# Integer weights added to minus eights by converting transfers, in an adaLN, attention and expert kernel

## The chip, the cores and the metric

The kernel runs on one core of a Trainium2 chip. The metric is the device time of one execution in microseconds (us), from the first to the last instruction with what lies around them. Two executions of the kernel before took 1765.98 and 1769.20 us (median 1767.59).

## The reference, cut to what matters

Thirty-two sequences of 64 tokens with 1024 features (2048 tokens) go through four stages.

1. A matrix chosen per sequence (64x64) mixes the tokens.
2. Attention with 32 query heads and 8 key and value heads of 128. All four weight matrices are stored as int32 numbers from 0 to 15 with one scale per 128 rows and column, and are used as
```
w = (qw.astype(jnp.float32) - ZERO) * jnp.repeat(scales, GS, axis=0)   # ZERO = 8, GS = 128
return x @ w
```
Queries and keys are rotated (rope), scores are masked causally, a softmax follows, and the output projection is of the same integer kind.
3. A GELU layer and a second projection with weights chosen per sequence.
4. A router over 8 experts (best two), a base matrix 1024x1024 and low-rank expert matrices, and a residual sum.

## The kernel before, in words

**Tiling.** Tokens go in four chunks of 512, and heads in eight groups g: one key head, four query heads and one value head, called units 0 (key), 1 to 4 (queries) and 5 (values). A step is one pair (g, c) of group and chunk. In step (g, c) the kernel works out the attention of (g, c), the projections of the next pair (called `ahead`), and the output projection of the pair before (called `out4`). There are 32 steps, the last one a special case, between a first part (stage 1 and the first projections) and a last part (stages 3 and 4).

**A quantum.** Each 128 rows of a weight have a scale of their own, so a projection is built as eight quanta: a quantum is two f16 matmuls of 512 columns (high and low half of the activations) into one PSUM bank. Between two quanta of a unit the bank is multiplied by the ratio of two scales, in place (`rescale`, `rescale_out` for the output projection, which has 8 tiles t of four quanta each). The matmul of the next quantum then adds on top. Units 0 and 3, 1 and 4, 2 and 5 share one bank each, and the output tiles alternate between two banks ("lanes"). A step has 48 quanta of units and 32 of the output, and 66 rescales between them: 59 on ScalarE (ACT) and 7 on VectorE (DVE).

**The order.** Every engine works through a list of its own written out by hand (`step` exists for SyncE, VectorE, ScalarE and TensorE), and semaphores tie the lists. So an engine whose next instruction is not ready stands still, whatever is ready behind it. After the eighth quantum of a unit VectorE forms two rope products (`rope_cos`, `rope_sin`). SyncE (SP) then swaps the halves of the second one by two transfers (`swap`), and VectorE adds them (`rope_add`).

**The integers.** Group 0's unit weights are loaded before the steps and converted by ScalarE (`first_int`, L1310). For groups 1 to 7 SP loads pieces of 256 KB int32 into two staging tiles (`load_int`, L393) and VectorE subtracts 8 and writes f16 (`int_piece`, L872): 12 pieces a group, eight of them in step c = 2 and four in c = 3. The output weights of each group come in eight such pieces in step c = 0 (`load_wo` L374, `wo_piece` L880). Each piece waits for its transfer, and for the last use of the weight that it overwrites. TensorE waits for `int_ready` or `wo_ready` before the first quantum that needs a piece. The scales of the next output weights are ready when VectorE has run `out_ratios` at the very end of its list of step c = 0 (L647), and ScalarE's first `rescale_out` of step c = 1 waits for that.

GpSimd (POOL) does little: memsets and a few reductions over partitions (L550), and in the last group 32 small transfers chosen by index (L567).

Of the kernel before, what the change touches and what calls it, by code (L numbers as in the profile page):

```python
# [10 lines left out]
REP = NH // NKV  # L11
# [41 lines left out]
def build(nc, x, cond_rep, ids_rep, seq_rep, len_rep, cond_w, s_q, s_q_cols, s_o_cols, s_k, s_v, s_o, q_q, q_k, q_v, q_o,  # L53
# [8 lines left out]
    with ctx:  # L62
# [6 lines left out]
        def sem(name):  # L69
# [16 lines left out]
        int_even = sb("int_even", [P, CH], i32)  # L86
        int_stage = [int_even[:, :], wts[:, V_END:STAGE_END].bitcast(i32)]
        spare = wts[:, CB_END:].bitcast(f32)
        wo_stage = [spare[:, CH * n:CH * (n + 1)].bitcast(i32).rearrange("p (h n) -> p h n", h=REP) for n in range(2)]
# [7 lines left out]
        int_late = work[:, 0:1024].bitcast(i32).rearrange("p (s n) -> p s n", s=2)  # L97
# [28 lines left out]
        sidx = int_even[0:1, 0:B]  # L126
# [20 lines left out]
                   wo_ready o_raw_in o_step o_ready y_zero tr_done x1_added  # L147
# [9 lines left out]
        int_in = [sem("int_in0"), sem("int_in1")]  # L157
        wo_in = [sem("wo_in0"), sem("wo_in1")]
# [159 lines left out]

        def first_int_place(p):

            return int_first[:, p, :] if p < 8 else int_stage[p % 2] if p < 10 else int_late[:, p - 10, :]
# [33 lines left out]
        def _(sp):  # L355
# [18 lines left out]
            def load_wo(g, t):  # L374

                src = q_o[ds(g * (REP * HD), REP * HD), P * t:P * (t + 1)].rearrange("(h p) n -> p h n", p=P)
                need(sp, S["wo_ready"], g * KT + (t - 1))
                sp.dma_start(wo_stage[t % 2], src).then_inc(wo_in[t % 2], 16)
# [14 lines left out]
            def load_int(g, p):  # L393

                src = int_source(g, p)
                sp.wait_ge(S["int_ready"], g * INT_PIECES + (p - 1))
                sp.dma_start(int_stage[p % 2].rearrange("p (k n) -> p k n", k=4), src).then_inc(int_in[p % 2], 16)
# [28 lines left out]
            load_wo(0, 0)  # L426
            load_wo(0, 1)
# [22 lines left out]
            def loads(p4, n):  # L450

                g, c = p4
                if c == 0 and n < 3:
                    load_wo(g, 2 * n + 2)
                    load_wo(g, 2 * n + 3)
                elif g + 1 == NKV:
                    last_loads(c, n)
                elif c == 0:
                    load_wo(g + 1, 0)
                    load_wo(g + 1, 1)  # L460
                elif c == 1:
                    if n == 0:
                        load_scales(g + 1)
                        load_out_scales(g + 1)
                    elif n == 1:
                        load_int(g + 1, 0)
                        load_int(g + 1, 1)
                elif c == 2:
                    load_int(g + 1, 2 * n + 2)
                    load_int(g + 1, 2 * n + 3)  # L470
                elif n == 0:
                    load_int(g + 1, 10)
                    load_int(g + 1, 11)

            def last_loads(c, n):

                if (c, n) == (0, 3):
                    sp.dma_start(a_raw.rearrange("p (k n) -> p k n", k=KT), a_t.rearrange("(k p) n -> p k n", p=P)).then_inc(S["a_in"], 16)
                if (c, n) == (1, 0):
                    sp.wait_ge(S["int_ready"], INT_PIECES * NKV)  # L480
# [64 lines left out]
        def _(gp):  # L545
            gp.memset(wc, 0.0).then_inc(S["wc_zero"], 1)

# [11 lines left out]
            over_partitions("stat_wb", 1, T_WB, T_WB + 1, "top_wb")  # L559
            over_partitions("stat_c2", 1, T_A, T_W2 + 1, "top_c2")  # L560
            over_partitions("stat_c2", 1, T_WS, T_BS + 1, "top_c2")
# [23 lines left out]
        def _(dve):  # L585
# [286 lines left out]
            def int_piece(g, p):  # L872

                u, half = p // 2, p % 2
                dve.wait_ge(int_in[p % 2], 16 * NI * g + 16 * (p // 2 + 1 - NI))
                dve.wait_ge(u_done[u], KT * NC * g + (4 * half + 4 - KT))
                dve.tensor_scalar(w_int[:, u, 4 * half:4 * half + 4, :].rearrange("p k n -> p (k n)"), int_stage[p % 2], -8.0, None,
                                  ALU.add).then_inc(S["int_ready"], 1)

            def wo_piece(g, t):  # L880

                dve.wait_ge(wo_in[t % 2], 16 * CT * g + 16 * (t // 2 + 1))
                need(dve, o_done[t % 2], upto((g, -1), CT * REP, REP * (t // 2) + REP))
                dve.tensor_scalar(w_out[:, :, P * t:P * (t + 1)], wo_stage[t % 2], -8.0, None, ALU.add).then_inc(S["wo_ready"], 1)

# [120 lines left out]
            def step(p4, ahead, out4, between, pieces):  # L1006

                rope_cos(p4, 4)
                rope_sin(p4, 4)
                soft_mask(p4, 0)  # L1010
                if out4:
                    rescale_out(out4, 1, 1)
                soft_max(p4, 0)
                between("rope", 4)
                if out4:
                    rescale_out(out4, 1, 2)
                rope_add(p4, 4)
                if out4:
                    add_out(out4, 0)
                rope_high(p4, 4)  # L1020
                if out4:
                    add_out(out4, 1)
                soft_shift(p4, 0)
                rope_split(p4, 4)
                rescale(ahead, 1, 3)
                rope_cos(ahead, 0)
                rope_sin(ahead, 0)
                soft_norm(p4, 0)
                soft_mask(p4, 1)
                soft_max(p4, 1)  # L1030
                rope_add(ahead, 0)
                if out4:
                    add_out(out4, 2)
                rescale(ahead, 2, 5)
                if out4:
                    add_out(out4, 3)
                rope_cos(ahead, 1)
                rope_sin(ahead, 1)
                pieces(4)
                rope_high(ahead, 0)  # L1040
                soft_shift(p4, 1)
                rope_split(ahead, 0)
                pt_copy(p4, 0)
                rope_cos(ahead, 2)
                rope_add(ahead, 1)
                pieces(0)
                rope_sin(ahead, 2)
                rope_high(ahead, 1)
                soft_norm(p4, 1)
                rope_split(ahead, 1)  # L1050
                rescale(ahead, 4, 2)
                if out4:
                    add_out(out4, 4)
                pieces(1)
                if out4:
                    add_out(out4, 5)
                rope_add(ahead, 2)
                rescale(ahead, 4, 3)
                rope_cos(ahead, 3)
                rope_sin(ahead, 3)  # L1060
                if out4:
                    rescale_out(out4, 7, 0)
                ctx_lo(p4, 0)
                pt_copy(p4, 1)
                rope_high(ahead, 2)
                pieces(2)
                rope_split(ahead, 2)
                between("rope", 1)
                rope_add(ahead, 3)
                if out4:  # L1070
                    add_out(out4, 6)
                between("rope", 2)
                between("rope", 3)
                v_drain(ahead)
                ctx_lo(p4, 1)
# [3 lines left out]
                pieces(3)  # L1079
# [48 lines left out]
            def group(g, first=False, last=False):  # L1128
# [20 lines left out]
                def int_pieces(i):  # L1149
# [995 lines left out]
```

## Time and profile before

| | |
|---|---|
| two executions | 1765.98 and 1769.20 us, median 1767.59 |
| profiled execution | 1768.48 us, its span 1766.8 us |
| busy in the span | TensorE 1669.2, VectorE 1501.2, ScalarE 1409.9, GpSimd 77.3 us |
| mean granted TensorE clock | 0.986 |
| DMA, share of 16 engines' span | 24.3% in SP's queue |
| chain that ended last | TensorE 54%, VectorE 28%, DMA 7%, ScalarE 3% |

Busy time is what an engine's instructions cover. TensorE's matmuls overlap each other and their ends are modelled, so its 94% doesn't say that no time is left there. The steps cover about 100 to 1378 us of the span.

### The profile page before, as it was taken

How to read it: one execution, taken by the hardware profiler on the slowest of the kernel's cores; microseconds unless marked ns; L12 is line 12 of the kernel's file. 1: busy time of each engine (PE TensorE's matmuls, PEld its weight loads, DVE VectorE, ACT ScalarE, POOL GpSimd, SP SyncE). 2: the span in 40 equal slices, each digit the busy share in tenths (PEclk: the TensorE clock that was granted, in tenths of full speed). 3: DMA queues.
4: the chain of work that ended last, by engine and by line, in shares of the span. 5: the costliest groups of instructions: out<-in, count | busy, mean ns of one | idle time of the engine just before them, and what ended most of it. 6: DMA issues, size and time to landing. Idle time of an engine off the chain costs nothing.

```text
span 1766.8 us, 29933 instructions
## 1 busy us (share of the span) xinstructions
PE 1669.2 (94%) x10838; PEld 808.8 (46%) x10838; DVE 1501.2 (85%) x2616; ACT 1409.9 (80%) x2399; POOL 77.3 (4%) x83
## 2 busy tenths in 40 slices
PE   5779999999999999999999999999999778999989
PEld 4534444444444444444444444444444334555544
DVE  5889999899989898999999898989998788776632
ACT  3769999999999999999999999999999675343410
POOL 0200000000000000000000000000003001111100
PEclk8899999999999999999999999999999989999999
DMA  6442222221312132222223121213134210100001
GB/s 216 147 108 71 62 58 67 61 78 43 81 47 79 47 84 56 78 60 67 66 55 84 44 78 48 79 44 95 45 90 126 97 58 32 73 37 25 37 25 48
DMA packets 133491, 123.51 MB, mean 70 GB/s; under 512 B 16604, under 2 KB 105060, under 8 KB 133348
## 3 DMA queue, kind: packets, MB, share of 16 engines
q1 hardware_dynamic: 131684, 120.43, 24.3%
q8 instruction: 88, 1.44, 0.3%
q0 software_dynamic: 1024, 1.05, 0.2%
q14 instruction: 55, 0.45, 0.1%
q10 hardware_dynamic: 640, 0.13, 0.0%
HBM read 72.29 MB, written 8.39 MB: 46 GB/s over the span
## 4 chain that ended last, share of the span: by engine, by line
PE 54%; DVE 28%; DMA 7%; issue 6%; ACT 3%; SPq 2%; DVEq 0%; POOL 0%; ACTq 0%; POOLq 0%
PE pj L1651 7%; PE pj L1653 6%; PE sa L2011 5%; PE sbk L2011 4%; DMA src<-work 4%; DVE y L844 4%; PE ex L1651 4%; PE sa L1711 4%; PE sbk L1711 4%; PE sbk L1713 3%; PE sa L1713 3%; PE ex L1653 3%; DVE work L774 3%; DVE work L763 2%; PE cx L1695 2%
## 5 line engine op out<-in xcount | busy, mean ns | idle before, releaser
L1344 ACT ACTIVATE pj<-pj,ratio 128x512 f32<-128x512 f32 x803 | 532.5, 683 | 48.2 <-PE pj L1653 44.0
L1651 PE MATMUL pj<-hid,wts 128*128 128x512 f16 x1024 | 392.0, 383 | 20.6 <-DVE src L780 6.7
L1653 PE MATMUL pj<-hid,wts 128*128 128x512 f16 x1024 | 389.9, 381 | 0.0
L1344 ACT ACTIVATE ex<-ex,ratio 128x512 f32<-128x512 f32 x417 | 282.4, 677 | 14.6 <-PE ex L1653 9.2
L1353 ACT ACTIVATE sbk<-sbk,wts 128x512 f32<-128x512 f32 x384 | 260.7, 679 | 13.2 <-PE sbk L1713 8.3
L1353 ACT ACTIVATE sa<-sa,wts 128x512 f32<-128x512 f32 x294 | 203.3, 691 | 6.9 <-PE sa L1713 6.1
L1651 PE MATMUL ex<-hid,wts 128*128 128x512 f16 x512 | 196.3, 383 | 12.5 <-DVE src L780 7.4
L1651 PEld LDWEIGHTS pj<-hid,wts 128*128 128x128 f16 x1024 | 99.4, 97 | 214.3 <-ACT pj L1344 132.4
L1653 PE MATMUL ex<-hid,wts 128*128 128x512 f16 x512 | 194.6, 380 | 0.0
L1653 PEld LDWEIGHTS pj<-hid,wts 128*128 128x128 f16 x1024 | 100.6, 98 | 64.7 <-issue 0.3
L816 DVE TENSOR_TENSOR work<-work,src 128x512 f32<-128x512 f32 x160 | 109.4, 684 | 17.9 <-DMA src<-work 14.5
L1711 PE MATMUL sbk<-wts 128*128 128x512 f16 x256 | 97.8, 382 | 7.1 <-ACT sbk L1353 5.8
L1711 PE MATMUL sa<-cb,wts 128*128 128x512 f16 x256 | 98.1, 383 | 5.8 <-DVE y L844 3.5
L1711 PE MATMUL sbk<-cb,wts 128*128 128x512 f16 x256 | 98.1, 383 | 5.6 <-ACT sbk L1353 4.0
L1651 PEld LDWEIGHTS ex<-hid,wts 128*128 128x128 f16 x512 | 49.7, 97 | 112.5 <-ACT ex L1344 56.4
L869 DVE TENSOR_SCALAR sa<-sa,wts 128x512 f32<-128x512 f32 x90 | 67.8, 753 | 39.3 <-PE sa L1713 38.8
L1711 PE MATMUL sa<-wts 128*128 128x512 f16 x256 | 98.2, 384 | 2.3 <-DVE sa L869 2.0
L844 DVE SCALAR_TENSOR_TENSOR y<-sa,wts,y 128x512 f32<-128x512 f32 x128 | 95.0, 742 | 4.1 <-PE sa L1713 4.1
L1713 PE MATMUL sa<-wts 128*128 128x512 f16 x256 | 98.0, 383 | 0.0
L844 DVE SCALAR_TENSOR_TENSOR y<-sbk,wts,y 128x512 f32<-128x512 f32 x128 | 95.2, 743 | 3.1 <-PE sbk L1713 2.5
L1713 PE MATMUL sa<-cb,wts 128*128 128x512 f16 x256 | 97.8, 382 | 0.0
L1713 PE MATMUL sbk<-cb,wts 128*128 128x512 f16 x256 | 97.8, 382 | 0.0
(254 smaller groups left out, 2965.2 us busy)
## 6 DMA issues: line engine op xcount, KB each, us to landing
src<-work SPq DMA_DIRECT2D x312, 128.0 KB, 2.3
wts<-qo_d SPq DMA_DIRECT2D x64, 256.0 KB, 3.1
y<-x_d SPq DMA_DIRECT2D x7, 2048.0 KB, 8.2
wts<-qq_d SPq DMA_DIRECT2D x35, 256.0 KB, 3.6
int_even<-qq_d SPq DMA_DIRECT2D x29, 256.0 KB, 2.8
out_d<-y SPq DMA_DIRECT2D x11, 512.0 KB, 2.6
hid<-wb_d SPq DMA_DIRECT2D x4, 1024.0 KB, 7.7
work<-wb_d SPq DMA_DIRECT2D x6, 512.0 KB, 4.3
```

The lines of the kernel that those rows point to most:

```text
L763: dve.scalar_tensor_tensor(out=rope_sum_of(u), in0=src, scalar=ratio[:, last:last + 1], in1=tables(cos_t, CB), op0=ALU.mult, op1=ALU.mult)
L774: dve.scalar_tensor_tensor(out=b, in0=src, scalar=ratio[:, last:last + 1], in1=tables(sin_t, CB), op0=ALU.mult, op1=ALU.mult).then_inc(S[" ...
L816: dve.tensor_tensor(ra[:, u % 2, :], ra[:, u % 2, :], turned_b[:, :], ALU.add).then_inc(S["rope_sum"], 1)
L844: dve.scalar_tensor_tensor(out=dst, in0=out_bank[t % 2][:, :], scalar=o_last[:, at:at + 1], in1=dst, op0=ALU.mult, op1=ALU.add).then_inc(y ...
L869: dve.tensor_scalar(out_bank[t % 2][:, :], out_bank[t % 2][:, :], o_ratio[:, REP * t + h:REP * t + h + 1], None, ALU.mult).then_inc(o_scal ...
L1344: act.activation(unit_bank[u][:, :], unit_bank[u][:, :], ACT.Copy, scale=ratio[:, KT * u + j:KT * u + j + 1]).then_inc(u_scaled[u], 1)
L1353: act.activation(out_bank[t % 2][:, :], out_bank[t % 2][:, :], ACT.Copy, scale=o_ratio[:, REP * t + h:REP * t + h + 1]).then_inc(o_scaled[ ...
L1651: mm(bank[:, :], w_int[:, u, j, :], hid[:, 0, j, CH * c:CH * (c + 1)], start=j == 0, stop=False, skip_group_check=True)
L1653: mm(bank[:, :], w_int[:, u, j, :], hid[:, 1, j, CH * c:CH * (c + 1)], start=False, stop=True, skip_group_check=True).then_inc(u_done[u], 1)
L1711: mm(out_bank[lane][:, :], w_out[:, h, P * t:P * (t + 1)], cbs[c % 2][:, 0, h, :], start=h == 0, stop=False, skip_group_check=True)
L1713: mm(out_bank[lane][:, :], w_out[:, h, P * t:P * (t + 1)], cbs[c % 2][:, 1, h, :], start=False, stop=True, skip_group_check=True).then_inc ...
L2011: mm(base_bank[n % 2][:, :], xpart(c, lx)[:, k, P * i:P * (i + 1)], wb16[lw][:, k, n0:n0 + 512], start=(k == 0 and (lx, lw) == (0, 0)), st ...
```

## The change: what it does

No integer weight of groups 1 to 7 and no output weight passes VectorE any more. A tile `minus8` (128x1024 f16, filled with -8 by GpSimd at the start) is copied over a weight by a transfer of SP (`fill`), as soon as the last use of that weight is over. Then GpSimd issues a transfer that reads the int32 numbers from HBM, converts them to f16 and adds them to what lies there (`accum_op=ALU.add`). Fills and adds count on two alternating semaphores each, and at most two of either are under way. A unit takes one fill of 256 KB and two adds of 256 KB int32; the output weights of a group take four fills of 256 KB and four adds of 512 KB. TensorE waits for the adds (`w_in`) ahead of the first quantum of a unit or of a pair of output tiles. Three of GpSimd's reductions of group 0 now stand between its transfers.

The lists of a step on VectorE, ScalarE, TensorE and SP are written in new orders. VectorE now does nine of the 66 rescales of a step and ScalarE 57. On SP the fills stand among the swaps. The first part, the last step and the last part keep their orders. Two staging tiles go, and the scratch memory for transfers issued by GpSimd doubles to 2048 bytes.

```diff
+        minus8 = wts[:, CB_END:CB_END + KT * P]
...
+        def wait_turn(engine, semaphores, turn):
+            engine.wait_ge(semaphores[turn % 2], 16 * (turn // 2 + 1))
...
-            def load_wo(g, t):
...
+            def fill(dst, turn, shape, **sizes):
+                if turn >= 2:
+                    wait_turn(sp, w_filled, turn - 2)
+                sp.dma_start(dst, minus8.rearrange(shape, **sizes)).then_inc(w_filled[turn % 2], 16)
+            def fill_wo(g, n):
+                for lane in range(2):
+                    need(sp, o_done[lane], upto((g, -1), CT * REP, REP * n + REP))
...
+                fill(w_out[:, :, 2 * P * n:2 * P * (n + 1)], wo_turn(g, n), "p (h n) -> p h n", h=REP)
...
-            def load_int(g, p):
...
+            def fill_unit(g, u):
+                sp.wait_ge(u_done[u], KT * NC * g)
+                fill(w_int[:, u, :, :], unit_turn(g, u), "p (k n) -> p k n", k=KT)
...
             def loads(p4, n):
                 g, c = p4
...
+                if c == 0:
+                    fill_wo(g, n)
...
                 elif c == 2:
...
+                    fill_unit(g + 1, n)
+                elif c == 3 and n == 0:
+                    fill_unit(g + 1, 4)
+                    fill_unit(g + 1, 5)
...
             def step(p4, ahead):
                 swap(p4, 4)
+                loads(p4, 0)
                 swap(ahead, 0)
+                loads(p4, 1)
                 swap(ahead, 1)
-                loads(p4, 0)
                 swap(ahead, 2)
-                loads(p4, 1)
+                loads(p4, 2)
                 swap(ahead, 3)
-                loads(p4, 2)
                 loads(p4, 3)
...
+            gp.memset(minus8, -8.0).then_inc(S["minus8_made"], 1)
...
+            def add_integers(dst, src, load):
+                if load >= 2:
+                    wait_turn(gp, w_in, load - 2)
+                gp.dma_start(dst, src, accum_op=ALU.add).then_inc(w_in[load % 2], 16)
+            def add_unit(g, u):
...
+                wait_turn(gp, w_filled, unit_turn(g, u))
+                for half in range(2):
...
+                    add_integers(w_int[:, u, 4 * half:4 * half + 4, :], src[rows].rearrange("(k p) n -> p k n", p=P), unit_load(g, u, half))
...
+            for g in range(NKV):
+                for n in range(CT):
+                    add_wo(g, n)
+                if g == 0:
+                    over_partitions("stat_wb", 1, T_WB, T_WB + 1, "top_wb")
+                if g + 1 < NKV:
+                    for u in range(NU - 1):
+                        add_unit(g + 1, u)
...
-            def int_piece(g, p):
...
-            def wo_piece(g, t):
...
             def quantum(p4, u, j):
...
-                if j % 4 == 0:
-                    pe.wait_ge(S["int_ready"], INT_PIECES * g + (2 * u + j // 4 + 1))
+                if g == 0:
+                    if j % 4 == 0:
+                        pe.wait_ge(S["int_ready"], 2 * u + j // 4 + 1)
+                elif j == 0:
+                    for half in range(2):
+                        wait_turn(pe, w_in, unit_load(g, u, half))
```

VectorE's rescales in a step are now `rescale(ahead, u, j)` for (u, j) = (2, 1), (1, 1), (0, 6), (2, 6), (5, 2), (5, 5), (4, 5) and `rescale_out(out4, t, h)` for (1, 0), (2, 2). Before they were (1, 3), (2, 5), (4, 2), (4, 3) and (1, 1), (1, 2), (7, 0).

## Rows read from the trace of the kernel before

**Rows 1.** Stretches: from:to length, busy us (instructions) by engine, clock, DMA share, GB/s
```profile
264.60:1378.10 1113.50, 1102.60 (x6809) 514.09 (x6808) 1027.85 (x1833) 1053.35 (x1810) 20.67 (x33) 1.00 0.26 68
...
179.70:222.50 42.80, 40.91 (x253) 18.88 (x252) 41.76 (x77) 39.03 (x68) 0.35 (x1) 1.00 0.26 69
...
428.80:469.40 40.60, 40.55 (x253) 19.14 (x252) 37.88 (x68) 38.89 (x67) 0.00 (x0) 1.00 0.27 72
469.40:510.80 41.40, 40.96 (x254) 18.95 (x253) 37.13 (x64) 39.00 (x68) 0.00 (x0) 1.00 0.23 59
510.80:551.80 41.00, 40.70 (x254) 19.16 (x253) 38.07 (x74) 38.98 (x67) 0.00 (x0) 1.00 0.27 71
551.80:593.30 41.50, 40.97 (x253) 18.85 (x252) 39.10 (x71) 39.13 (x67) 0.00 (x0) 1.00 0.23 58
```

**Rows 2.** Waits of TensorE's weight loads, 264.6 to 1378.1: total us, times, longest
```profile
PEld pj L1651 <- ACT pj L1344: 104.8, 364, 0.5
...
PEld sa L1711 <- DVE sa L869: 4.9, 14, 0.7
```

**Rows 3.** Timeline of TensorE: start us, us, engine, line, operation, out<-in, count
```profile
484.04 0.86 PE L1673 MATMUL tp<-kb,qb 128*128 128x64 f16 x24
...
490.86 0.60 PE L1685 MATMUL tp<-small,work 128*128 128x128 f32 x4
...
494.41 1.16 PE L1695 MATMUL cx<-pt,vb 64*128 64x128 f32 x16
...
513.52 0.38 PE L1711 MATMUL sa<-wts 128*128 128x512 f16 x1
...
514.81 0.39 PE L1651 MATMUL pj<-hid,wts 128*128 128x512 f16 x1
```

**Rows 4.** Waits of ScalarE and VectorE, 264.6 to 1378.1: total us, times, longest
```profile
ACT sbk L1353 <- DVE wts L657: 4.3, 7, 0.6
...
DVE wts L877 <- DMA wts<-qv_d: 2.1, 6, 0.5
```

**Rows 5.** Groups by line: shapes xcount | busy us, mean ns | idle before
```profile
L763 DVE SCALAR_TENSOR_TENSOR work<-pj,ratio,cos_t 128x512 f32<-128x512 f32 x128 | 94.9, 741 | 0.1
...
L884 DVE TENSOR_SCALAR wts<-wts 128x512 f16<-128x512 int32 x64 | 24.3, 418 | 0.7 <-DMA wts<-qo_d 0.6
...
L877 DVE TENSOR_SCALAR wts<-wts 128x512 f16<-128x512 int32 x42 | 17.6, 420 | 2.7 <-DMA wts<-qv_d 2.4 <-DMA wts<-qq_d 0.3
L877 DVE TENSOR_SCALAR wts<-int_even 128x512 f16<-128x512 int32 x42 | 17.6, 419 | 2.2 <-DMA int_even<-qv_d 2.2
```

**Rows 6.** Timeline of ScalarE, two rescales one after the other
```profile
600.14 0.65 ACT L1353 ACTIVATE sbk<-sbk,wts 128x512 f32<-128x512 f32 x1
600.71 0.66 ACT L1344 ACTIVATE pj<-pj,ratio 128x512 f32<-128x512 f32 x1
```

**Rows 7.** DMA issues by tile: queue, count, KB each, median us from issue to landing
```profile
src<-work SPq DMA_DIRECT2D x312, 128.0 KB, 2.3
wts<-qo_d SPq DMA_DIRECT2D x64, 256.0 KB, 3.1
...
work<-wse_d POOLq DMA_DIRECT2D x32, 32.0 KB, 2.3
```

**Rows 8.** Issuing instructions of two lines: ns min/median/max, first and last start us
```profile
L447 SPq DMA_DIRECT2D src<-work x156: 482/483/551, 103.1 to 1379.7; - x156
...
L567 POOL DMA_DIRECT2D work<-wse_d x32: 518/518/848, 1320.0 to 1365.4; - x32
```

**Rows 9.** Timelines of VectorE and GpSimd beside each other, at two places
```profile
77.17 4.63 DVE L809 CAST qb<-work 128x512 f16<-128x512 f32 x1
...
74.49 7.03 POOL L558 MEMSET y<- 128x4096 f32 x2
...
1330.00 0.41 DVE L809 CAST qb<-work 128x512 f16<-128x512 f32 x1
...
1329.99 0.53 POOL L567 DMA_DIRECT2D work<-wse_d  x1 [0.85 <-issue]
```

More of the change, by code:

```diff
@@ L1004, in base_add, with step @@
                                          op0=ALU.mult, op1=ALU.add).then_inc(S["result"], 1)
-            def step(p4, ahead, out4, between, pieces):
+            def step(p4, ahead, out4, between):
                 rope_cos(p4, 4)
                 rope_sin(p4, 4)
+                if out4:
+                    rescale_out(out4, 1, 0)
                 soft_mask(p4, 0)
-                if out4:
-                    rescale_out(out4, 1, 1)
+                rescale(ahead, 2, 1)
                 soft_max(p4, 0)
[L1014 to L1017, printed above, removed]
+                rescale(ahead, 1, 1)
+                soft_shift(p4, 0)
@@ L1018, in step @@
                 if out4:
                     add_out(out4, 0)
+                between("rope", 4)
+                rope_add(p4, 4)
                 rope_high(p4, 4)
+                rescale(ahead, 0, 6)
                 if out4:
                     add_out(out4, 1)
-                soft_shift(p4, 0)
                 rope_split(p4, 4)
-                rescale(ahead, 1, 3)
                 rope_cos(ahead, 0)
                 rope_sin(ahead, 0)
+                if out4:
+                    rescale_out(out4, 2, 2)
@@ L1040, in step @@
                 rope_high(ahead, 0)
+                between("rope", 1)
+                rescale(ahead, 2, 6)
+                soft_max(p4, 1)
+                rope_split(ahead, 0)
+                rope_add(ahead, 1)
+                rope_cos(ahead, 2)
+                rope_sin(ahead, 2)
                 soft_shift(p4, 1)
-                rope_split(ahead, 0)
+                if out4:
+                    add_out(out4, 5)
+                rope_high(ahead, 1)
                 pt_copy(p4, 0)
-                rope_cos(ahead, 2)
@@ L1045, in step @@
[L1045 to L1048, printed above, removed]
+                rope_split(ahead, 1)
                 soft_norm(p4, 1)
-                rope_split(ahead, 1)
-                rescale(ahead, 4, 2)
+                rescale(ahead, 5, 2)
                 if out4:
                     add_out(out4, 4)
-                pieces(1)
-                if out4:
-                    add_out(out4, 5)
                 rope_add(ahead, 2)
-                rescale(ahead, 4, 3)
@@ L1059, in step @@
                 rope_cos(ahead, 3)
+                ctx_lo(p4, 0)
                 rope_sin(ahead, 3)
-                if out4:
-                    rescale_out(out4, 7, 0)
-                ctx_lo(p4, 0)
                 pt_copy(p4, 1)
                 rope_high(ahead, 2)
-                pieces(2)
+                rescale(ahead, 5, 5)
                 rope_split(ahead, 2)
-                between("rope", 1)
+                between("rope", 2)
+                between("rope", 3)
+                rescale(ahead, 4, 5)
@@ L1078, in step @@
                 rope_split(ahead, 3)
-                pieces(3)
                 between("end", 0)
@@ L1200, in group @@
                     else:
-                        step((g, c), (g, c + 1) if c + 1 < NC else (g + 1, 0), None if first and c == 0 else (g, c - 1), between, pieces)
+                        step((g, c), (g, c + 1) if c + 1 < NC else (g + 1, 0), None if first and c == 0 else (g, c - 1), between)
             def first_rope(u):
@@ L1388, in step @@
                 if out4:
-                    rescale_out(out4, 1, 0)
-                rescale(ahead, 2, 1)
-                if out4:
                     rescale_out(out4, 0, 1)
@@ L1448, in step @@
+                rescale(ahead, 4, 2)
                 ctx_hi(p4, 0)
```

288 lines of the change are left out of this document (127 added, 161 removed).

## The prediction

> **What bounds the kernel now.** I read the stretches first, then the waits of TensorE, then its timeline, then the price of what moves. The 27 steps of groups 1 to 7 without the last one take 1113.5 of the 1766.8 us, 41.24 us each, at a granted clock of 1.00 [rows 1]. There TensorE shows busy 1102.6 us, but that is no proof that it is full. A 512-column matmul is shown as 0.38 us, while six matmuls start within 514.81 - 513.52 = 1.29 us, 0.215 us each [rows 3]. A step has 160 of these, 34.4 us. Two sets of scores (0.86 us each), three sets of transpositions (0.60) and two of value products (1.16) come on top: 5.8 us [rows 3]. Each of these seven sets ends in a modelled tail of some 0.17 us that lies over the next matmul, so TensorE's own work is between 34.4 + 5.8 - 1.2 = 39.0 and 40.2 us; I take 39.7. A step of 41.24 us thus holds about 1.5 us in which TensorE waits.
>
> Whom it waits for is plain. The weight loads wait 364 times for ScalarE's rescale of one kind of bank alone (104.8 us, the largest wait) and 14 times for VectorE's [rows 2]. The waits overlap a running matmul for the most part, so their sum is no time to win, but the counts tell which engine is late. ScalarE is busy 38.9 to 39.1 us of each step, VectorE 37.1 to 39.1 [rows 1].
>
> The reader is to see one more thing in the stretches. Group 2's four steps take 40.6, 41.4, 41.0 and 41.5 us. VectorE converts eight pieces in c = 0, none in c = 1, eight in c = 2 and four in c = 3, and yet the step without any is among the longest, with VectorE least busy (37.13 us) [rows 1]. So conversions do not cost a step by VectorE's load. Two small waits are what sets the odd steps apart: in c = 1 ScalarE waits up to 0.6 us for the ratios of the output weights, seven times in seven groups; in c = 3 the value pieces wait up to 0.5 us for their transfer [rows 4].
>
> **The change part by part.**
>
> *Conversions removed.* 64 + 42 + 42 = 148 instructions of 418 to 420 ns, 59.5 us of VectorE, 20 in each group or 8.4 us per four steps [rows 5]. Directly that is worth nothing, by the step without conversions. Indirectly it removes the two small waits: the ratios come at the end of VectorE's list, behind two pieces of 0.42 us that go, and the value pieces no longer stand in that list. If c = 1 and c = 3 come down to the mean of the other two (40.8), a group wins 0.6 + 0.7 = 1.3 us, and 27 steps win 1.3 x 27/4 = 8.8 us. The bounds are 0 (the wait moves to another instruction) and 8.8.
>
> *Two rescales of each step move from ScalarE to VectorE.* Rescales on ScalarE follow each other at 0.57 us [rows 6], so ScalarE loses 1.14 of 39.0 us. VectorE loses 2.1 us of conversions in the mean and gains two rescales of 0.74 us (the rope product of the same shape shows 741 ns, [rows 5]), so it has some 0.6 us less to do. What that does to a step has to be bounded. If the step followed ScalarE's load, it would be 41.24 x 37.85/38.99 = 40.0 us. If TensorE then waits for VectorE instead, nothing is won beyond the first item, and a step is 41.24 - 0.33 = 40.9 us. I take 40.5, nearer to the even steps of [rows 1]. The new order is not looser: by the lists, five quanta follow their predecessor with only two quanta between where three did before, and four times the first quantum of an output tile comes three quanta after the last tile on its bank, where it was four to seven, with a VectorE addition in between. From 40.9 to 40.5 is 0.4 x 27 = 10.8 us; bounds 0 and 0.9 x 27 = 24.3.
>
> *Group 0.* Its step c = 2 takes 42.8 us with VectorE busy 41.76 [rows 1]: there VectorE is the limit. Eight pieces go (3.3 us) and two rescales come (1.5), so 1.8 us at most. For the other two full steps of that group I take 0.8 each: 3.4 us together; bounds 0 and 5.
>
> *Fills and adds.* The DMA engines are busy 23 to 27% of a step [rows 1], so their capacity covers 2.5 MB of fills more per group. What matters is time of arrival. An output weight is free within step c = 0 and needed at the same place of the next step, about 40 us later: hidden. Units 4 and 5 are filled at the start of step c = 3 and needed 21 and 26 us into it, units 0, 1 and 3 have 23 us or more: hidden. Unit 2 is the tight one. Between its last quantum in step c = 2 and its first one in c = 3 stand 32 quanta (13.8 us), the value products, two transpositions and one set of scores, in all 17.8 us. Ahead of its fill on SP stands the swap of unit 2, which waits for VectorE's rope products. The chain: three VectorE instructions (2.1 us), two swap issues and the fill's own on SP (3 x 0.48, [rows 8]), the fill's landing (2.3 us for 128 KB between tiles, 3.1 for 256 KB from HBM, [rows 7]), two issues on GpSimd, the second add's landing. The trace of before has no converting or adding transfer. The nearest issue on GpSimd takes 0.52 us for 64 rows [rows 8]; an add has 512, so it takes between 0.52 and 8 x 0.52 = 4.2 us. The landing of an add, behind its issue, is between 2.3 - 0.5 = 1.8 us [rows 7] and 2 x 3.1 = 6.2 us (it also reads its destination). Together 8.7 to 21.2 us against 17.8. I take 0 lost, as the middle is 15; the upper end costs 3.4 us in each of seven groups, 24 us. By the Trainium skill, page "DMA: Bandwidth & Descriptors", section "Anatomy of one DMA — SWDGE (gpsimd) path", many descriptors can be made before their number shows, which would put the issue near the lower end and the loss at 0; no row here shows it.
>
> *Waits added, and who stands behind them.* On SP the swaps stand behind each fill. A fill waits for a quantum that lies ahead of the rope product that the next swap needs, so the wait itself costs nothing in the list; if that cover is gone, a late swap stops `rope_add` on VectorE and then a rescale. On GpSimd three reductions of group 0 stand behind adds; they are needed a step later. TensorE's wait for both halves of a unit is ahead of its first quantum alone. The memset of the -8 runs on GpSimd before VectorE's first maxima are ready. The first part and the end are not touched: 0.
>
> *Sum.* 1768.5 (the profiled execution; span 1766.8) - 8.8 - 10.8 - 3.4 = **1745 us**, with 0 for transfers. The median of the runs, 1767.6, is 0.9 us lower, so against it the sum would give 1744.6; I stay at 1745.
>
> **Rivals.**
>
> *Near TensorE's floor.* ScalarE with 1.1 us more room is on time, and steps fall to 39.8 to 40.1 us: 1768.5 - 27 x 1.14 to 1.44 - 5 = 1725 to 1733. For it: ScalarE is by far the engine waited for [rows 2]. Against: no step of [rows 1] comes under 40.6, and both other engines then work 94% of a step in lists that can't be left.
>
> *VectorE takes ScalarE's place, or unit 2 comes late.* A step's gain is eaten by additions that must now be on time, or 24 us by late integers: 1745 + 10.8 to 24 = 1756 to 1769, no change. For it: the freed time of VectorE is worth nothing in c = 1. Against: 14 waits for VectorE's rescale where ScalarE has 364.
>
> *Descriptor work locks VectorE out, slower.* A cast of VectorE that began at 77.17 beside memsets of GpSimd took 4.63 us, until the second of these was over, instead of 0.41 [rows 9]. If an issue of an add blocks a cast in this way, the place is the `rope_high` casts, 16 in a group. With 16 issues of length L in a group's 165 us, a cast meets one with chance 16 L/165 and waits L/2: 0.78 L x L us in a group, 5.6 L x L in all 116 issues. L = 4.2 us gives 99 us: 1745 + 99 = 1844. It is slower than before by 2% (1803) from L = 3.2 us on. Against: a cast that ran beside an issue of GpSimd (1330.00 and 1329.99) took 0.41 us as ever [rows 9], and below L = 1 it is 6 us. The Trainium skill, page "SBUF — State Buffer", section "Who interferes with whom", says that casts may take a port pair shared with GpSimd, and that whoever issues first holds it for the whole instruction. The memset row agrees with it, the row of the issue does not show it. By that rule alone, at the shortest issue, the sum would be 1745 + 1.5 = 1746.5.
>
> **How the numbers follow.** A difference of 2% is about what a measurement of this kernel can tell from no change: 1732 and 1803 are the marks. Forecast, 1734 to 1756: 0.44. Near the floor: 0.20. No change, up to 1780 with both its mechanisms: 0.22. Port lock, slower: 0.14. The range leaves out the slower case and the lowest part (0.06) of the floor case: 1726 to 1780. Faster by over 2%: 0.20, as only the floor case gets there; within: 0.44 + 0.22 = 0.66; slower: 0.14.
>
> **What would show it.** Right: c = 1 and c = 3 as short as c = 0 and c = 2, all near 40.5; ScalarE busy near 37.9 us in a step; no wait of ScalarE for the ratios; casts at 0.41 us; no wait of TensorE for a DMA at the first quantum of unit 2. Wrong: waits for VectorE's rescales and additions as many as for ScalarE's (VectorE took its place); TensorE's weight loads released by a DMA early in c = 3 (late integers); casts longer than 1 us beside GpSimd's issues (the lock); SP waits that make the rope sums late.

## The result, and the profile after

The changed kernel takes 1820.8 us (1820.4 to 1821.2) against 1767.6 us: ratio 1.0299, interval 1.0267 to 1.0332. It is slower by 3%, where 1745 us was forecast and the range ended at 1780. The profiled execution's span is 1818.1 us, 51.3 us more than before.

Stretches of the changed kernel: from:to and length, then busy us (instructions) of TensorE, its weight loads, VectorE, ScalarE and GpSimd, then the granted clock, the DMA share and GB/s. The first four lines are the steps of group 2, the counterparts of the four in [rows 1]; then come the long stretch of 27 steps and three short cuts around one wait.

```profile
443.80:485.50 41.70, 40.64 (x253) 19.43 (x252) 36.99 (x63) 38.07 (x65) 3.88 (x3) 1.00 0.43 70
485.50:526.60 41.10, 40.81 (x253) 19.45 (x252) 37.87 (x65) 38.17 (x65) 1.30 (x1) 1.00 0.24 47
526.60:568.10 41.50, 40.63 (x253) 19.43 (x252) 38.05 (x70) 38.07 (x65) 7.78 (x6) 1.00 0.44 75
568.10:614.10 46.00, 42.44 (x254) 19.92 (x253) 38.22 (x66) 38.52 (x65) 7.78 (x6) 0.96 0.42 60
269.20:1428.80 1159.60, 1109.21 (x6809) 528.62 (x6808) 1025.16 (x1759) 1030.26 (x1756) 151.13 (x133) 0.99 0.38 66
...
594.00:597.80 3.80, 1.19 (x8) 0.56 (x6) 3.80 (x8) 1.69 (x3) 0.56 (x1) 1.00 0.75 100
597.80:600.00 2.20, 2.14 (x6) 0.83 (x7) 0.40 (x1) 1.24 (x2) 0.00 (x0) 0.60 0.02 7
600.00:602.00 2.00, 2.00 (x7) 0.78 (x6) 1.27 (x3) 1.50 (x4) 0.00 (x0) 0.59 0.00 0
```

ScalarE's busy time did fall, from 39.0 to 38.2 us a step in the mean. But of these four steps only the second got shorter, by 0.3 us, and the fourth got 4.5 us longer than in [rows 1]. The fourth steps are longer in every group: those (c = 3) of groups 0 to 6 last 46.8, 51.2, 46.0, 48.8, 46.0, 47.4 and 47.2 us, 333.3 us together; before, the same seven took 42.1, 41.3, 41.5, 41.4, 42.1, 41.4 and 41.5 us, 291.3 together. These 42.0 us are most of the 51.3.

What TensorE waits for there (waits of TensorE over the 27 steps: us in total, times, longest):

```profile
PE ex L1664 <- DMA wts<-qv_d: 21.5, 6, 4.4
...
PE ex L1664 <- DMA wts<-qq_d: 7.7, 4, 2.8
```

The larger wait is for the values' unit, the last of the six. The other one is for unit 2, the second to be started in a step. TensorE's line for it in group 1, 4.4 us into the fourth step, is

```profile
396.98 0.58 PE L1664 MATMUL ex<-hid,wts 128*128 128x512 f16 x1 [2.80 <-DMA wts<-qq_d]
```

The two add up to 29.2 us, and to 33.2 us with the fourth step of group 0, which lies ahead of the 27 steps: the values' unit is late in all seven groups (23.8 us), unit 2 in five of them (9.4 us). The timeline of GpSimd over one step and a half shows why (start us, us, engine, line, operation, tiles, count, and the idle time before it with what ended it):

```profile
541.28 1.29 POOL L579 DMA_DIRECT2D wts<-qk_d  x1 [50.87 <-DMA wts<-wts]
546.17 1.30 POOL L579 DMA_DIRECT2D wts<-qk_d  x1 [3.60 <-DMA wts<-qk_d]
551.28 1.29 POOL L579 DMA_DIRECT2D wts<-qq_d  x1 [3.82 <-issue]
...
588.23 1.29 POOL L579 DMA_DIRECT2D wts<-qv_d  x1 [3.13 <-issue]
593.26 1.30 POOL L579 DMA_DIRECT2D wts<-qv_d  x1 [3.75 <-DMA wts<-qv_d]
```

The twelve adds of a group start one by one: eleven gaps in 593.26 - 541.28 = 51.98 us, 4.73 us each. An add takes 1.3 us to issue, and it lands 4.2 to 4.9 us after the start of its issue in this group (4.7 in the median of all 116). Each of the later eleven begins 0.26 to 0.33 us after the one before it has landed, although the program allows two under way, and none of the 116 begins before that. For half of the gaps the profile names a landing, for the other half "issue", that is, nothing that the semaphores explain. The line of the adds itself (issue in ns, minimum, median, maximum; idle before it; landing in us):

```profile
L579 POOL DMA_DIRECT2D wts<-qq_d x56: 1286/1301/1384, 206.4 to 1270.6; - x56
...
  issue: 124.9, 37
  DMA wts<-qq_d: 98.5, 27
...
DMA to landing us min/median/max: 4.1/4.7/6.5
```

The second thing to see is what follows a wait. TensorE's timeline at the values' first quantum:

```profile
592.58 0.38 PE L1666 MATMUL ex<-hid,wts 128*128 128x512 f16 x1
...
597.86 0.38 PE L1664 MATMUL ex<-hid,wts 128*128 128x512 f16 x1 [2.67 <-DMA wts<-qv_d]
...
600.03 0.63 PE L1664 MATMUL ex<-hid,wts 128*128 128x512 f16 x1
600.46 0.63 PE L1666 MATMUL ex<-hid,wts 128*128 128x512 f16 x1
```

After the wait the matmuls start 0.43 us apart, not 0.215: the clock granted between 597.8 and 602.0 is 0.59 to 0.60 in the mean of the two cuts above, that is, mostly the lower of its levels, 1.2 GHz. The mean of 0.96 over the whole step stands for 0.04 x 46 = 1.8 us of work lost. The same over the seven fourth steps (clock 0.93 to 0.97, where it was 1.00 before) is 14 us. With the 33.2 us of waits that makes 47 us. These steps grew by 42.0 us over the kernel before, and they take 48.9 us more than in the run without transfers below (284.4 us), which has the same orders.

### The profile page after: what moved, and what is told of

The parts are those of the page before. It is cut to its first block and busy times, and to the rows that moved or that the text cites. A ratio compares the mean times of both kernels' runs of the same rounds, so it can differ in the third digit from the quotient of the medians.

```text
span 1818.1 us, 29662 instructions
## 1 busy us (share of the span) xinstructions
PE 1678.6 (92%) x10838; PEld 826.7 (45%) x10838; DVE 1497.9 (82%) x2531; ACT 1381.3 (76%) x2336; POOL 229.8 (13%) x200
## 3 DMA queue, kind: packets, MB, share of 16 engines
q0 software_dynamic: 62272, 20.46, 13.8%
## 5 line engine op out<-in xcount | busy, mean ns | idle before, releaser
L1353 ACT ACTIVATE pj<-pj,ratio 128x512 f32<-128x512 f32 x803 | 521.7, 669 | 57.7 <-PE pj L1666 48.6
L1353 ACT ACTIVATE ex<-ex,ratio 128x512 f32<-128x512 f32 x324 | 215.2, 664 | 57.7 <-PE ex L1666 57.4
L1362 ACT ACTIVATE sa<-sa,wts 128x512 f32<-128x512 f32 x354 | 236.7, 669 | 25.6 <-PE sa L1726 25.0
L1362 ACT ACTIVATE sbk<-sbk,wts 128x512 f32<-128x512 f32 x354 | 236.4, 668 | 20.5 <-PE sbk L1726 14.1
L1664 PE MATMUL ex<-hid,wts 128*128 128x512 f16 x512 | 198.1, 387 | 54.6 <-DMA wts<-qv_d 23.8
L863 DVE TENSOR_TENSOR work<-work,src 128x512 f32<-128x512 f32 x160 | 109.6, 685 | 41.7 <-DMA src<-work 41.2
L900 DVE TENSOR_SCALAR ex<-ex,ratio 128x512 f32<-128x512 f32 x124 | 92.9, 749 | 27.0 <-PE ex L1666 26.5
L1724 PE MATMUL sa<-cb,wts 128*128 128x512 f16 x256 | 99.0, 387 | 6.6 <-DVE y L891 4.2
L900 DVE TENSOR_SCALAR pj<-pj,ratio 128x512 f32<-128x512 f32 x93 | 70.4, 757 | 40.0 <-PE pj L1666 39.9
L1724 PE MATMUL sa<-wts 128*128 128x512 f16 x256 | 97.9, 382 | 4.4 <-DVE y L891 4.4
L810 DVE SCALAR_TENSOR_TENSOR work<-pj,ratio,cos_t 128x512 f32<-128x512 f32 x128 | 95.5, 746 | 4.5 <-PE pj L1666 0.3
L579 POOL DMA_DIRECT2D wts<-qo_d x32 | 41.8, 1305 | 452.1 <-DMA wts<-wts 452.1
```

What stands on the lines that cost most here:

```text
L579: gp.dma_start(dst, src, accum_op=ALU.add).then_inc(w_in[load % 2], 16)
L810: dve.scalar_tensor_tensor(out=rope_sum_of(u), in0=src, scalar=ratio[:, last:last + 1], in1=tables(cos_t, CB), op0=ALU.mult, op1=ALU.mult)
L863: dve.tensor_tensor(ra[:, u % 2, :], ra[:, u % 2, :], turned_b[:, :], ALU.add).then_inc(S["rope_sum"], 1)
L900: dve.tensor_scalar(unit_bank[u][:, :], unit_bank[u][:, :], ratio[:, KT * u + j:KT * u + j + 1], None, ALU.mult).then_inc(u_scaled[u], 1)
L1353: act.activation(unit_bank[u][:, :], unit_bank[u][:, :], ACT.Copy, scale=ratio[:, KT * u + j:KT * u + j + 1]).then_inc(u_scaled[u], 1)
L1362: act.activation(out_bank[t % 2][:, :], out_bank[t % 2][:, :], ACT.Copy, scale=o_ratio[:, REP * t + h:REP * t + h + 1]).then_inc(o_scaled[ ...
```

## The experiments

**First: which part of the change costs what.** The room for descriptors alone (the scratch memory for GpSimd's transfers); the change without transfers; the kernel before without conversions; the transfers under the old orders.

```diff
ring3k     -dynamic_dma_scratch_size=2048
           +dynamic_dma_scratch_size=3072
new_none   changed kernel, but fill_wo and add_wo for group 0 alone; no fill_unit, no add_unit
old_none   kernel before, but load_int and int_piece return at once, load_wo and wo_piece for g > 0
old_adds   ring3k with the lists (`step`) of VectorE, ScalarE and TensorE of the kernel before
```

> The changed kernel with 3072 instead of 2048 bytes of scratch for GpSimd's transfers. In the changed kernel the twelve adds of a group start 4.7 us apart, one by one, though the semaphores allow two. Theory A (room for descriptors holds the second add back): two adds overlap, the value unit's last add lands some 15 to 20 us earlier, no wait of TensorE for qv_d, step c = 3 falls from 46-51 to 41-42.5 us, total 1775 to 1790 us. Rival B (the transfers themselves are served one at a time): two start together but each takes 9 us, step c = 3 stays over 45 us, total 1815 to 1825 us.

Measured: 1780.9 us, ratio 1.0086 (1.0068 to 1.0105). 1 KB more of room per partition takes 40 us away. GpSimd's timeline in the same place:

```profile
529.28 2.61 POOL L579 DMA_DIRECT2D wts<-qk_d  x2 [50.80 <-DMA wts<-wts]
536.15 2.62 POOL L579 DMA_DIRECT2D wts<-qq_d  x2 [4.26 <-DMA wts<-wts]
...
562.17 2.62 POOL L579 DMA_DIRECT2D wts<-qq_d  x2 [6.09 <-DMA wts<-wts]
566.92 1.28 POOL L579 DMA_DIRECT2D wts<-qv_d  x1 [2.13 <-DMA wts<-qq_d]
568.45 1.30 POOL L579 DMA_DIRECT2D wts<-qv_d  x1 [0.25 <-issue]
```

The two adds of a unit now go out together (x2 in 2.61 us), they wait mostly for the copy they add to, and the last is out 39 us after the first, not 52. TensorE no longer waits for any add in the steps. The fourth steps take 41.2 to 42.6 us, together 292.9, which is 40.4 less than with 2048 bytes, and the clock stays at 1.00 in them.

> The changed kernel with its new orders, but without fills and adds of groups 1 to 7 (all groups use the integers of group 0, so that part of the work is left out). Theory A (new orders are worth what was forecast and only the transfers spoil it): 40.5 us per step, 1745 us. Rival C (new orders are no better than the old): steps 41.0 to 41.4 us as before, 1760 to 1770 us. Rival D (new orders are worse): over 1775 us.

> The kernel before, without loads and conversions of integers for groups 1 to 7 (all groups use the integers of group 0, so that part of the work is left out). The prediction's step 'conversions removed': c = 1 and c = 3 come down to the others, 8 to 10 us less, 1757 to 1760 us. Rival E (conversions on VectorE hide nothing else and cost what they take, 59 us less some cover): under 1745 us. Rival F (they cost nothing at all): 1764 to 1770 us.

Measured: 1759.4 us (ratio 0.9959, 0.9946 to 0.9972) and 1756.2 us (0.9945, 0.9928 to 0.9962). With the new orders the steps are as short as theory A gave, and the time is just under what rival C gave. Between the same two points, the starts of the steps (1, 0) and (7, 1), 25 steps take 1029.0 us in the kernel before. One stretch of each of the two runs, columns as above, first the new orders, then the old ones:

```profile
263.40:1276.90 1013.50, 1010.97 (x6303) 488.31 (x6302) 941.77 (x1633) 949.90 (x1625) 0.00 (x0) 1.00 0.15 34
```

```profile
259.97:1277.59 1017.62, 1015.78 (x6302) 475.94 (x6300) 915.59 (x1583) 971.65 (x1675) 0.00 (x0) 1.00 0.15 34
```

So all conversions together, with their transfers, cost 1029.0 - 1017.6 = 11.4 us of these steps, and the new orders win 4.1 us more, 0.16 us a step. A step of the new orders alone lasts 40.54 us. They lose this again at the two ends. (7, 1) and (7, 2) together take 89.7 us against 83.8. (0, 0), where group 0's copies and adds still run, takes 39.8 against 36.7; it takes 35.6 to 35.8 in the runs below that have only one of the two, so this is not the orders' doing. Against the kernel before, 1766.9 us beside these runs, the change without its transfers wins 7.5 us by the medians (0.4%), and the removal of the conversions alone 10.6 us (0.6%). By the 25 steady steps alone it would be 15.5 us.

> The changed kernel with the fills and adds and SP's new order, 3072 bytes of scratch, but VectorE's, ScalarE's and TensorE's lists of the kernel before without the conversions. Theory A: as ring3k, but with old lists: 1760 to 1790 us, and the difference to ring3k is that of old and new orders. Rival B (adds are served one at a time whatever the scratch): over 1805 us.

Measured: 1800.1 us (1.0186, 1.0169 to 1.0203). With the transfers the new lists are worth 19 us, not 4. The old ones lose most of it in c = 0, 344.5 us for these eight steps against 329.5. VectorE waits 60.0 us for swaps there from (1, 0) to (7, 1), against 32.7 with the new lists, so the new lists bear late swaps better. SyncE's list is the new one in both; what part of it is the old lists' poor fit to that list was not run.

**Second: what costs the other 21.5 us of 1780.9 - 1759.4.** VectorE's waits for the swaps grew with it. All of these have room for 3072 bytes.

```diff
ring3k_base  -if (c, n) in ((1, 1), (2, 1)):   load_base(c - 1)
             +if (c, n) in ((1, 2), (2, 2)):   load_base(c - 1)
adds_only    fill_wo, fill_unit return at once; GpSimd waits for u_done and o_done
fills_only   no add_wo, no add_unit; TensorE waits for w_filled
pool_fill    ring3k_base with fill_wo, fill_unit in GpSimd's list, each ahead of its adds
```

> 3072 bytes of descriptors; SyncE's copies of the minus eights are left out for all groups, so the numbers pile up in the tiles; GpSimd's adding transfers stay and wait for the users of the tile itself. Without both the time was 1759.4 us, with both 1780.9 us. Theory 1 (the adds, some 528 packets each, share the DMA engines with the swaps and delay them): stays near 1778 us, with VectorE's waits for the swap, now 39.6 us, at 30 us or more. Theory 2 (the copies stand on SyncE's own queue among the swaps, and delay them): 1760 to 1764 us, those waits under 15 us.

> 3072 bytes of descriptors; the copies of the minus eights stay on SyncE's queue, and GpSimd's adding transfers are left out, so the weights of groups 1 to 7 are all minus eight; TensorE waits for the copies instead. Theory 1 (the adds delay the swaps): 1760 to 1764 us, VectorE's waits for the swap under 15 us. Theory 2 (the copies do): near 1778 us, those waits 30 us or more. If each has a part, this and the run without copies lie between and their excesses over 1759.4 us add up to about 21 us.

Measured: 1783.4 us with the adds alone, 1764.6 us with the copies alone. The adds cost most of it. The copies alone cost some 5 us, with 21.4 us of VectorE's waits for swaps where the theory gave under 15, and the two excesses (24.0 and 5.3 us) add up to more than the 21.5. How the adds cost it is read from the waits of VectorE and TensorE from 266 to 1315 us, first with all transfers (3072 bytes):

```profile
DVE work L863 <- DMA src<-work: 32.7, 34, 2.3
...
PE sa L1724 <- DVE y L891: 12.3, 16, 2.0
```

and then without, in the new orders; this is the line of VectorE that answers:

```profile
DVE work L862 <- DMA src<-work: 5.0, 5, 3.1
```

Without transfers TensorE waits for VectorE's additions (`add_out`) not once in this stretch. The reading is: a swap beside adds lands later, `rope_add` holds up VectorE's list, the addition behind it is late, and the output tile's first quantum waits.

The first link can be seen in the traces. In none of the runs does a swap wait on SyncE: over the steps from (1, 0) to (7, 1) it is issued 0.7 us after its rope product at the latest. So the copies in SyncE's list don't hold the swaps up. What changes is the landing. In the changed kernel 66 of these 125 swaps met packets of GpSimd's queue (over 50 of them), and both their transfers had landed 4.06 us after the first issue, in the mean; the other 59 took 3.08 us. With the adds alone (`adds_only`) it is 4.38 against 3.07 us, and without transfers all take 3.01.

The mean share of the DMA engines' busy time, 0.24 to 0.44 a step, hides why. Two stretches of the changed kernel, first one with an add alone, then one with an add and a swap (columns as at the top, the share before the last number):

```profile
586.00:587.70 1.70, 1.70 (x9) 0.78 (x8) 0.67 (x2) 1.70 (x4) 0.00 (x0) 1.00 1.01 73
590.20:592.60 2.40, 2.40 (x13) 1.08 (x11) 1.76 (x3) 2.20 (x4) 0.00 (x0) 1.00 1.12 156
```

While the packets of one add pass, the engines are busy all the time (1.01; packets can overlap, so the share can pass 1), at only 73 GB/s. The Trainium skill, page "DMA: Bandwidth & Descriptors", section "Queues, rings and completion order", says that each DMA engine serves the queues with work in turn, a packet at a time. The trace agrees as far as it shows it: a swap that meets an add lands about 1 us later.

The last link, from late swaps to the time, is shown as far as the two go together. VectorE's waits for swaps and the length of the 25 steps from (1, 0) to (7, 1), in us, for all runs of the new lists but the changed kernel itself, whose fourth steps wait for adds (runs not met yet follow below):

| run | waits | 25 steps |
|---|---|---|
| new_none | 1.8 | 1013.4 |
| plain_only | 15.0 | 1022.9 |
| fills_only | 15.9 | 1022.2 |
| pool_fill | 24.0 | 1028.2 |
| plain2k | 28.6 | 1036.3 |
| paced | 31.1 | 1035.0 |
| ring3k | 32.7 | 1036.6 |
| adds_only | 32.9 | 1037.8 |
| ring3k_base | 34.7 | 1039.9 |
| halves2k | 35.5 | 1036.3 |

> The changed kernel with 3072 bytes of descriptors, the base load back behind its swap, and the copies of the minus eights started from GpSimd's queue, each ahead of its add, and no longer by SyncE. Theory 1 (the adds delay the swaps): 1773 to 1778 us, as with the copies on SyncE. Theory 2 (the copies on SyncE's queue delay them): 1755 to 1765 us. A third way: each copy takes GpSimd's time and descriptor room too, the adds of a step come late again, and the time goes to 1790 us or more, with TensorE waiting for the values' unit in the fourth steps.

Measured: 1770.8 us (1.0017, 1.0002 to 1.0032), the lowest time of all runs that keep both adds and copies, and no faster than the kernel before. It lies between the two theories. VectorE waits 24.0 us for swaps in that stretch.

> The changed kernel with room for 3072 bytes of descriptors a partition, and with the load of the next base matrix back behind the swap of its step, where the kernel before has it. Theory 1 (the load, 1 MB, put ahead of two swaps on SP's queue, holds them up in the steps (7,1) and (7,2), which took 44.8 us each against 41.4 and 43.1 before): these steps come back to 41 to 43 us and the time from 1780.9 to about 1775 us. Theory 2 (the new orders of the engines are what is slow there): no change, 1780 us.

Measured: 1781.8 us: the time did not move, but the step did. (7, 1) takes 40.7 us against 43.9, and 40.7 and 41.3 us in the other two runs with this edit. The run without transfers shows the mechanism by itself (SyncE, then VectorE):

```profile
1292.36 1.12 SPq L511 DMA_DIRECT2D hid<-wb_d  x2
1296.44 0.49 SPq L473 DMA_DIRECT2D src<-work  x1
...
1303.50 0.69 DVE L862 TENSOR_TENSOR work<-work,src 128x512 f32<-128x512 f32 x1 [3.15 <-DMA src<-work]
```

Two loads of 1 MB are issued 4 us ahead of the swap, which lands at 1303.5, and VectorE waits 3.15 us. The 3 us stay below the spread of the runs (1778.8 to 1785.5), and (7, 2) did not get shorter (44.6 us, 43.9 before this edit).

**Third: what of an add fills the room, and what delays the swaps.**

```diff
plain2k     -gp.dma_start(dst, src, accum_op=ALU.add)
            +gp.dma_start(dst, src)
plain_only  the same edit in adds_only (3072 bytes, no copies)
halves2k    each add cut into two of half the rows, four semaphores in place of two (2048 bytes)
paced       ring3k_base; add_unit first waits until the adds of the unit before have landed
```

> The changed kernel, 2048 bytes of descriptors as there, but GpSimd's transfers only convert and no longer add, so the minus eight is missing from the weights of groups 1 to 7 and from all output weights; copies and waits stay. Theory 1 (an adding transfer also reads its target, which is what fills the descriptor room; a plain one needs about half): two fit, GpSimd issues them back to back, the fourth steps fall from 46 to 51 us to 41 to 43 us, and the time comes to 1781 us or less. Theory 2 (the room goes by source rows, 512 of them, whether added or not): the second transfer of a unit still waits 3 to 4 us and the time stays at 1810 to 1821 us.

Measured: 1777.6 us (1.0061, 1.0038 to 1.0084). With the 2048 bytes of the change, two plain transfers fit: GpSimd issues both in 1.48 us, and the fourth steps are at 40.6 to 41.2 us. The line of the transfers, whose packets number as many as before (62272 on GpSimd's queue in both):

```profile
L579 POOL DMA_DIRECT2D wts<-qq_d x56: 742/750/969, 199.5 to 1223.7; - x56
...
DMA to landing us min/median/max: 3.1/3.7/5.3
```

So it is the adding that needs the room: its issue takes 1.30 us against 0.75, its landing 4.7 against 3.7.

> The changed kernel with its 2048 bytes of descriptors, but each adding transfer is cut into two of half the rows, with up to four under way. Theory 1 (the room in bytes holds the next transfer back: the room for one whole transfer takes two or three halves): a half is issued while the one before it is still landing, GpSimd no longer idles 3 to 4 us at each, and the time falls to 1781 to 1800 us. Theory 2 (a transfer of this queue has to land before the next starts, whatever its size): 24 landings of some 3 to 4 us a group, later than now, 1820 us or more.

Measured: 1781.7 us (1.0087, 1.0063 to 1.0112), with the 2048 bytes of the change. GpSimd's timeline:

```profile
535.57 4.94 POOL L580 DMA_DIRECT2D wts<-qq_d  x4 [1.49 <-DMA wts<-wts]
544.55 4.94 POOL L580 DMA_DIRECT2D wts<-qq_d  x4 [4.04 <-DMA wts<-wts]
```

Four halves go out in 4.94 us without a gap, where two whole adds took 4.7 us each. In all 42 units the fourth half starts 0.36 us after the first has landed, so the room holds three halves at a time. A transfer need not land before the next starts; it has to find room in the scratch memory. The twelve whole adds' time is won back to the last 1 us of the run with 3072 bytes.

> 3072 bytes of descriptors, no copies of minus eights, and the transfers convert without adding (the minus eight is missing); the run with adding transfers and no copies took 1783.4 us, the one with neither 1759.4 us. Theory 1 (the reading back and adding is what loads the DMA engines and delays the swaps): 1760 to 1768 us, VectorE's waits for swaps under 20 us against 40.3. Theory 2 (the many small source rows do, added or not): 1775 to 1784 us, those waits 30 us or more.

Measured: 1767.6 us (1.0001, 0.9990 to 1.0012) against 1783.4 with adding: of the adds' 24 us over the run without transfers, the converting costs about 8 and the adding about 16. VectorE's waits for swaps fall from 40.3 to 20.9 us, just above what the first theory gave; the time is in its range.

> 3072 bytes of descriptors, base load behind its swap, copies on SyncE; GpSimd waits until both adds of a unit have landed before it starts the next unit's, so that at most two add at a time, in pairs some 7 us apart. With copies on SyncE and no such wait the time was 1781.8 us, with the copies on GpSimd's queue, which paces the adds in the same way, 1770.8 us. Theory 1 (pacing the adds leaves the swaps room): 1768 to 1774 us. Theory 2 (it was the copies' leaving SyncE's queue): 1778 to 1785 us, or more if the fourth steps wait again.

Measured: 1777.8 us (1.0055, 1.0037 to 1.0073). It lies between the two theories, and its interval overlaps that of the run without pacing (1.0055 to 1.0095). Why the copies on GpSimd's queue come 7 us lower still (1770.8) stays open. VectorE waits less for swaps there, but the swaps themselves don't land earlier: those beside GpSimd's packets take 4.02 us, against 3.88 with the copies on SyncE. That the copies leave SyncE's queue is not the whole of it, as taking them away with adds unpaced won nothing (1783.4 against 1781.8).

## Why the prediction was wrong

*Fills and adds: the step that failed.* "Units 4 and 5 are filled at the start of step c = 3 and needed 21 and 26 us into it ... hidden" took each unit by itself. The adds of a group stand in one queue in order, and the working never added them up. Twelve times the 4.73 us of one add are 56.8 us; the first starts 541.28 - 526.60 = 14.7 us into step c = 2, so the last lands 71.5 us after that step's start, 30 us into the next. It is needed at 26; TensorE had other quanta for a while and then stood 2.7 us in this group, up to 4.4 in others. Nor had the sum a price for the lower clock behind such a wait, 14 us over the seven groups. My own bounds would have shown the risk: at a landing of 6.2 us twelve in a row take 74 us. The price of the queue was 0 in the sum and 40 us on the chip. That the descriptor room would allow only one add at a time was in no row of before; that it was a resource to be bounded could be seen in the change, which doubled it.

Unit 2, the one called tight and priced at 0, failed by the same step. In the changed kernel its first quantum waited 1.4 to 2.8 us in five of seven groups, 9.4 us together, so this sign of being wrong came. The chain of 8.7 to 21.2 us let the two adds of unit 2 overlap and left out the adds of units 0 and 1 that stand ahead of them. In the run with 3072 bytes, with room for two adds, no quantum waits for a query unit. The bounds of a single add held: an issue of 1.3 us (0.52 to 4.2), a landing of 3.4 us behind it (1.8 to 6.2). The rule of the Trainium skill quoted there ("DMA: Bandwidth & Descriptors", "Anatomy of one DMA — SWDGE (gpsimd) path"), that many descriptors can be made before their number shows, agrees with the issues (a half add takes 1.20 us at the least, a whole one 1.29). The loss of 0 that I hung on it did not come true, as the issue was not what the adds waited for.

*"Capacity covers."* The share of busy DMA time rose from 0.23 to 0.27 [rows 1] to at most 0.44 in the mean of a step, but it is 1 while an add's packets pass, and swaps that meet them land late. Wherever the room sufficed for two adds, the time stayed 11 to 24 us over the run without transfers. The sentence on a late swap, that it "stops `rope_add` on VectorE and then a rescale", named the path, but priced it only for SyncE's order, at nothing.

*Conversions removed:* 8.8 us forecast, 11.4 us measured over 25 steps, more than the upper bound. The mechanism held in the main: with the conversions gone, in group 2, c = 1 (40.66 us) is as short as c = 0 (40.64), and c = 3 comes down to 40.81. But c = 2 got shorter too, by 0.35 us, which the working had at nothing. *Two rescales moved:* mis-sized. 10.8 us forecast, 0.16 x 27 = 4.3 us measured. The step of 40.5 us came out (40.54), but because the conversions were worth more and the orders less. ScalarE's relief became idle time: between the two stretches without transfers its busy time falls by 971.7 - 949.9 = 21.8 us and the time by 4.1. *Group 0's* 3.4 us came by the sum and not by the reason: without transfers its steps c = 1 to 3 take 124.4 us against 128.1, but c = 2, where VectorE was taken for the limit, stayed at 42.9 against 42.8, and in the changed kernel the late adds made it 130.8.

*"The first part and the end are not touched: 0"* failed by 3 us: the new order of SyncE moves the load of 2 MB ahead of a swap in (7, 1).

*The rivals.* Late integers were there as a rival with up to 24 us, on unit 2 and against a time of 1769; the mechanism was of that kind, but 9.4 us of it fell on unit 2 and 23.8 us on the other end of the queue. The port lock did not show. VectorE's casts in the changed kernel (ns, minimum, median, maximum) have the same median as the cast of 0.41 us in [rows 9], and of the 19 that ran beside one of the 116 issues of 1.3 us, 16 took 0.42 to 0.48 us and three 0.60 to 0.65.

```profile
L856 DVE CAST qb<-work x96: 410/418/4625, 64.3 to 1434.0; 128x512 f16<-128x512 f32 x96
```

The one of 4.6 us stands beside a memset, as in [rows 9]. So the 0.14 for a slower time stood for a mechanism that did not come, and the one that came had no chance of its own.

## What to carry to other kernels

When work moves from an engine to a queue of transfers, add up the whole queue against the window between the last use and the next first use of what it fills; pricing each transfer by its own due time hides exactly this. Look for the resource that limits how many are under way, and for the short transfers on the critical path that will share the engines; for these a mean share of busy DMA time says little. And measure the ceiling first: the work taken off VectorE was worth 0.6%, about what the transfers cost even at their best (1770.8 us against 1759.4).

## What the runs showed of the hardware

- An adding transfer of 512 rows took 1.29 us to issue on GpSimd and 4.7 us to land, in the median; one that only converts, 0.74 and 3.7 us. A row count halved left the add's issue at 1.20 us or more.
- 2048 bytes of scratch memory a partition held one adding transfer of 512 rows or three of 256, but two converting ones of 512; 3072 bytes held two adding ones.
- While an add's packets passed alone, the DMA engines were busy all the time at 73 GB/s. Swaps that met such packets took 4.06 us in the mean of 66, the others 3.08.
- A wait of 2.7 us of TensorE for a transfer was followed by matmuls at half speed (0.43 us apart, the lower level of the clock). With a mean of 0.595 over 4.2 us, 1.7 us were lost on top of it.
- Beside one 128x2048 operation of GpSimd of 3.60 us, a cast of VectorE took 3.84 us, in the step (7, 2) of the run with the base load moved back; beside issues of adds none took over 0.65 us in the changed kernel.
